# Turning whole tiles and keeping two sets of gathered rows in a cross-feature network with a tower

### Which function is being tuned?

```python
e = jnp.stack([tbl_0[ids[:, 0]], tbl_1[ids[:, 1]], ..., tbl_31[ids[:, 31]]], axis=1)   # (1024, 32, 16)
x0 = e
xk = x0
outs = []
for W in (W0, W1, W2):                      # (32, 32, 64), (32, 64, 64), (32, 64, 64)
    xk = jax.nn.relu(jnp.einsum('bmd,bhd,mhk->bkd', x0, xk, W))
    outs.append(jnp.sum(xk, axis=2))
z = jnp.concatenate(outs, axis=1)           # (1024, 192)
h = jnp.concatenate([z, dense_ctx], axis=1) # (1024, 208)
h = jnp.maximum(h @ W_top1 + b_top1, 0.0)   # 512
h = jnp.maximum(h @ W_top2 + b_top2, 0.0)   # 256
y = h @ W_top3
```

### What does the change do?

The rows of a tile are transposed as they are, in four blocks of 8 fields by 16 dims, once per tile: the partition of the result is (field, dim), its column the sample. ScalarE copies them to `lines`, and five DMAs store them for all four pairs at once, in pieces of 512 bytes. `x4` is read back from `wheel` by four DMAs per pair (that of pair 0 is still transposed). `rows` has two slots, and the gathers run two pairs further ahead (GATHER_LEAD). The rotations of `xb` go by 1 field and steps of 8, in place of 4 and steps of 1, and so do the weights; the last block of layer 1 uses 128 partitions in place of 32. The wait of GpSimd for the spread of the rows becomes one for the turn of the tile before the last.

```diff
 L1_TILES = L1_FULL + 1
 SLOTS = 5
-STORES = 5
-WHEEL = STORES * FIELDS
+EIGHTS = 4
+STORES = EIGHTS + 1
+WHEEL = P128 + FIELDS // EIGHTS
+ROW = DIM * P128
+GATHER_LEAD = 2
 DVE_PAIRS = 3
 MT = FIELDS // 4
...
         ids_sb = sb("ids_sb", [P128, FIELDS], I32)
-        rows = sb("rows", [P128, FIELDS, DIM])
+        rows = sb("rows", [P128, 2, FIELDS, DIM])
         ids0_sb = sb("ids0_sb", [P128, FIELDS], I32)
         ids_wide = sb("ids_wide", [P128, PICKED * P128], I32)
         ids_low = sb("ids_low", [P128, PICKED], I32)
-        rows4 = sb("rows4", [P128, DIM, 4, FIELDS])
+        rows4 = sb("rows4", [P128, DPP, 4, FIELDS])
+        lines = sb("lines", [P128, 2 * EIGHTS - 1, P128])
         ident = sb("ident", [P128, P128])
         x4 = sb("x4", [P128, 2, COLS])
...
 
-        wheel = nc.dram_tensor("wheel", (PPT, WHEEL, COLS), F32, kind="Internal").ap()
+        wheel = nc.dram_tensor("wheel", (2, WHEEL, ROW), F32, kind="Internal").ap()
 
 
...
             return t % SLOTS, 16 * (t // SLOTS + 1)
+
+        def wait_x4(eng, t):
+
+            if t == 0:
+                eng.wait_ge(x0_ready, 1)
+            else:
+                eng.wait_ge(x4_loaded[t % 2], 16 * 4 * (t // 2 + t % 2))
+
+        def wait_gathered(eng, tile):
+
+            if tile == 0:
+                eng.wait_ge(gathered0, 16 * (FIELDS - PICKED))
+                eng.wait_ge(picked_stored, len(banks))
+            else:
+                for c in range(PPT):
+                    eng.wait_ge(gathered[c], 16 * TPC * tile)
+
+        def turn_at(p, g):
+
+            if p == PPT + 1:
+                return 1 if g == 1 else None
+            tile = (p + 2) // PPT
+            return tile if g == 2 and (p + 2) % PPT == 0 and 2 <= tile < TILES else None
...
 
-                s, j = t % SLOTS, t % PPT
-                sp.wait_ge(wheel_stored[j % 2], 16 * STORES * (t // 2 + 1))
+                s = t % SLOTS
                 for v0, loaded, product in ((0, low_loaded[s], GROUPS - 1), (GROUP, top_loaded[s], GROUPS)):
 
                     if t >= SLOTS:
                         sp.wait_ge(z_ready[1], GROUPS * (t - SLOTS) + product)
-                    src = wheel[j, 4 * v0:, :]
-                    src = bass.AP(src.tensor, src.offset, [[COLS, P128], [4 * COLS, GROUP], [1, COLS]])
+                    src = wheel[t // PPT % 2, v0:, COLS * (t % PPT):]
+                    src = bass.AP(src.tensor, src.offset, [[ROW, P128], [ROW, GROUP], [1, COLS]])
                     sp.dma_start(xb[:, s, v0:v0 + GROUP, :], src).then_inc(loaded, 16)
 
-            def store_fields(t):
-
-                j = t % PPT
-                sp.wait_ge(x4_ready, t + 1)
+            def load_x4(t):
+
+                wait(sp, z1_ready, 2 * (t - 2) + 2)
+                src = wheel[t // PPT % 2, 0:FIELDS, COLS * (t % PPT):COLS * (t % PPT + 1)]
+                for q in range(4):
+                    sp.dma_start(x4[QUAD * q:QUAD * (q + 1), t % 2, :], src).then_inc(x4_loaded[t % 2], 16)
+
+            def store_lines(tile):
+
+                slot = tile % 2
+                if tile >= 2:
+                    for t in range(PPT * (tile - 2), PPT * (tile - 1)):
+                        s, loads = load_of(t)
+                        sp.wait_ge(low_loaded[s], loads)
+                        sp.wait_ge(top_loaded[s], loads)
+                    for t in (PPT * (tile - 1) - 2, PPT * (tile - 1) - 1):
+                        wait_x4(sp, t)
+                rows_b = FIELDS // EIGHTS
                 for b in range(STORES):
 
-                    first = b % 4
-                    sp.dma_start(wheel[j, FIELDS * b:FIELDS * (b + 1), :], x4[first:first + FIELDS, j % 2, :])\
-                        .then_inc(wheel_stored[j % 2], 16)
+                    count = EIGHTS if b < EIGHTS else 1
+                    sp.wait_ge(lines_ready, 2 * tile + (1 if b in (0, EIGHTS) else 2))
+                    dst = wheel[slot, FIELDS * b:, :]
+                    dst = bass.AP(dst.tensor, dst.offset, [[P128, P128], [rows_b * ROW, count], [1, P128]])
+                    sp.dma_start(dst, lines[:, b % EIGHTS:b % EIGHTS + count, :]).then_inc(wheel_stored[slot], 16)
+
+            def wait_stored(tile):
+
+                sp.wait_ge(wheel_stored[tile % 2], 16 * STORES * (tile // 2 + 1))
 
             def step(tile, j):
                 t = PPT * tile + j
 
+                if t == PPT:
+                    store_lines(1)
                 if in_range(t):
-                    store_fields(t)
-                    load_xb(t)
-
-                c = (j + 2) % PPT
-                nxt = tile + (1 if j < 2 else 2)
-                if 2 <= nxt < TILES:
-                    sp.wait_ge(gathered[c], 16 * TPC * (nxt - 1))
-                    load_ids(nxt, c)
-
+                    if j == 0:
+                        wait_stored(tile)
+                    if t < SLOTS:
+                        load_xb(t)
+                    if t > 0:
+                        load_x4(t)
+                    if t >= SLOTS:
+                        load_xb(t)
+                if turn_at(t, 2):
+                    store_lines(turn_at(t, 2))
+
+                nxt = tile + 2
+                if nxt < TILES:
+                    sp.wait_ge(gathered[j], 16 * TPC * (nxt - 1))
+                    load_ids(nxt, j)
+
+            store_lines(0)
             steps(step)
             sp.wait_ge(y_ready, 2)
...
-                if not isinstance(tile, int) or tile > 1:
-                    pool.wait_ge(rows_spread, PPT * tile)
+                wait(pool, tile_turned, tile - 1)
 
                 pool.sem_inc(gather_let_go, 1)
                 for n in range(TPC * c, TPC * (c + 1)):
                     pool.indirect_dma_start(
-                        out=rows[:, n, :], out_offset=None, in_=tables[n],
+                        out=rows[:, tile % 2, n, :], out_offset=None, in_=tables[n],
                         in_offset=bass.IndirectOffsetOnAxis(ap=ids_sb[:, n:n + 1], axis=0),
                     ).then_inc(gathered[c], 16)
...
 
                     wait(pool, l1_done, t - 1)
                     pool.tensor_tensor(z1[:, slot, 0:L1_FULL, :],
                                        x4[:, slot, :].unsqueeze(1).broadcast_to([P128, L1_FULL, COLS]),
                                        xb[:, s, 0:L1_FULL, :], ALU.mult).then_inc(z1_ready, 1)
                     pool.wait_ge(top_loaded[s], loads)
-                    pool.tensor_tensor(z1[0:FIELDS, slot, L1_FULL, :], x4[0:FIELDS, slot, :],
-                                       xb[0:FIELDS, s, L1_FULL, :], ALU.mult).then_inc(z1_ready, 1)
-                if not isinstance(tile, int) or tile + 1 < TILES:
-                    gather(tile + 1, j)
+                    pool.tensor_tensor(z1[:, slot, L1_FULL, :], x4[:, slot, :], xb[:, s, L1_FULL, :], ALU.mult)\
+                        .then_inc(z1_ready, 1)
+                ahead = PPT * (tile + 1) + j + GATHER_LEAD
+                if ahead < PPT * TILES:
+                    gather(ahead // PPT, ahead % PPT)
                 for n in range(2):
                     lag = 4 + 2 * n
                     i, jj = tile + (j - lag) // PPT, (j - lag) % PPT
                     if not isinstance(i, int) or 0 <= i < TILES:
                         dim_sum(n, i, jj)
 
+            for c in range(GATHER_LEAD):
+                gather(1, c)
             steps(step)
 
 
         @block.scalar
         def _(act):
-            def spread_rows(tile, pairs=range(PPT)):
-
-                first = isinstance(tile, int) and tile == 0
-                if first:
-                    act.wait_ge(gathered0, 16 * (FIELDS - PICKED))
-                    act.wait_ge(picked_stored, len(banks))
-                else:
-                    for c in range(PPT):
-                        act.wait_ge(gathered[c], 16 * TPC * tile)
...
-                    nc.scalar.activation(rows4[:, dims, :, :], src.broadcast_to([P128, DPP, 4, FIELDS]), ACT.Copy)\
-                        .then_inc(rows_spread, 1)
+            def copy_lines(tile, part):
+
+                act.wait_ge(tile_turned, tile + 1)
+                if tile > 0:
+                    act.wait_ge(wheel_stored[(tile - 1) % 2], 16 * STORES * ((tile - 1) // 2 + 1))
+                a, n = (0, EIGHTS) if part == 0 else (EIGHTS, EIGHTS - 1)
+                nc.scalar.activation(lines[:, a:a + n, :].rearrange("p f b -> p (f b)"), turned[:, 0:n * P128],
+                                     ACT.Copy).then_inc(lines_ready, 1)
 
             def relu(n, tile, jj, done, done_at, sums, halves):
...
 
-            def to_sbuf(p, tile, j):
-
-                slot = j % 2
-                act.wait_ge(pair_turned, p + 1)
-
-
-                wait(act, z1_ready, 2 * (p - 2) + 2)
-                if p >= PPT:
-                    s, loads = load_of(p - PPT)
-                    act.wait_ge(top_loaded[s], loads)
-                nc.scalar.activation(x4[:, slot, :], turned[:, :], ACT.Copy).then_inc(x4_ready, 1)
-
```

(131 more changed lines are left out.)

3 lines of the change are left out of this document (removed).

### What did one profiled run look like?

One profiled execution on the slowest core, in us unless ns is written; L12 is line 12 of the kernel. 1 busy time (PEld: TensorE's weight loads), 2 busy tenths in 40 slices (PEclk: granted clock), 3 DMA queues, 4 the chain that ended last, 5 costly groups with the idle time before them and its releaser, 6 DMA issues.

```text
span 682.1 us, 8795 instructions
## 1 busy us (share of the span) xinstructions
PE 628.8 (92%) x3226; PEld 273.1 (40%) x3226; DVE 590.3 (87%) x293; ACT 352.3 (52%) x594; POOL 477.5 (70%) x383
## 2 busy tenths in 40 slices
PE   7869979979999899979999899979998899999998
PEld 6734533423433334423343334423443334333453
DVE  5567969978999899978998999969997999999920
ACT  0504745474555655484555555385545555554522
POOL 7778388888888788887888788877887543520210
PEclk9988989998999999989999999979999899999999
DMA  9577173424444444414444444433443444400000
GB/s 298 139 239 242 49 245 84 141 91 130 144 147 147 147 147 148 146 40 130 146 142 132 146 147 147 147 100 105 137 128 120 143 143 143 143 0 1 2 1 0
DMA packets 55277, 85.75 MB, mean 126 GB/s; under 512 B 12177, under 2 KB 16225, under 8 KB 55106
## 3 DMA queue, kind: packets, MB, share of 16 engines
q1 hardware_dynamic: 47650, 83.22, 36.4%
q0 software_dynamic: 7584, 1.96, 3.3%
HBM read 74.66 MB, written 10.49 MB: 125 GB/s over the span
## 4 chain that ended last, share of the span: by engine, by line
DVE 27%; POOL 20%; PE 18%; issue 15%; DMA 11%; ACT 7%; SPq 1%; ACTq 0%; DVEq 0%; POOLq 0%
DVE z L603 24%; POOL rows L328 13%; PE acc_l L731 9%; DMA rows<-tbl,ids_sb 4%; DMA xb<-wheel 4%; POOL z L383 3%; ACT rows L415 3%; PE acc_l L742 2%; DMA wheel<-x 2%; PE acc_l L716 2%; POOL z L387 2%; POOL zacc L343 2%; SPq L296 1%; ACT xk L438 1%; PE xk L696 1%
## 5 line engine op out<-in xcount | busy, mean ns | idle before, releaser
L603 DVE TENSOR_TENSOR z<-xb,xk 128x2048 f32<-128x2048 f32 x256 | 564.5, 2278 | 50.9 <-ACT xk L438 22.4
L731 PE MATMUL acc_l<-z,w_sb 128*64 128x512 f32 x1920 | 448.8, 609 | 31.0 <-DVE z L603 30.4
L328 POOL DMA_INDIRECT rows<-tbl,ids_sb x224 | 216.5, 967 | 74.1 <-issue 73.5
L731 PEld LDWEIGHTS acc_l<-z,w_sb 128*64 128x64 f32 x1920 | 152.3, 139 | 265.0 <-issue 264.4
L383 POOL TENSOR_TENSOR z<-x,xb 128x2048 f32<-128x2048 f32 x29 | 132.3, 4561 | 50.2 <-DMA xb<-wheel 50.1
L442 ACT ACTIVATE xk<-r 32x512 f32<-32x512 f32 x256 | 151.6, 592 | 15.3 <-DVE z L603 11.5
L424 ACT ACTIVATE r<-acc_l 64x256 f32<-64x256 f32 x72 | 27.3, 380 | 174.0 <-PE acc_l L716 157.3
L716 PE MATMUL acc_l<-z,w_sb 128*64 128x256 f32 (+1 forms) x640 | 90.7, 395 | 10.9 <-DVE z L618 7.2
L716 PEld LDWEIGHTS acc_l<-z,w_sb 128*64 128x64 f32 (+1 forms) x640 | 49.9, 139 | 74.7 <-issue 60.5
L438 ACT ACTIVATE xk<-r 64x512 f32<-64x512 f32 x128 | 76.2, 596 | 6.1 <-DVE z L603 3.6
L343 POOL TENSOR_TENSOR zacc<-zacc,r 128x512 f32<-128x512 f32 (+1 forms) x32 | 41.0, 1282 | 45.9 <-ACT r L428 30.7
(11 more groups left out here) (63 smaller groups left out, 158.5 us busy)
## 6 DMA issues: line engine op xcount, KB each, us to landing
xb<-wheel SPq DMA_DIRECT2D x64, 1024.0 KB, 5.9
wheel<-x SPq DMA_DIRECT2D x160, 64.0 KB
rows<-tbl,ids_sb POOLq DMA_INDIRECT x224
xb<-pack SPq DMA_DIRECT2D x1, 1152.0 KB, 10.1
w_sb<-w_cin SPq DMA_DIRECT2D x2, 512.0 KB, 9.0
ids_wide<-ids_picked SPq DMA_DIRECT2D x1, 640.0 KB, 5.0
xb<-pack SPq DMA_DIRECT2D x1, 640.0 KB, 7.3
ids_wide<-ids_picked SPq DMA_DIRECT2D x1, 576.0 KB, 6.0
```

The lines of the kernel that those rows point to most:

```text
L328: pool.indirect_dma_start(out=rows[:, n, :], out_offset=None, in_=tables[n], in_offset=bass.IndirectOffsetOnAxis(ap=ids_sb[:, n:n + 1], ax ...
L603: nc.vector.tensor_tensor(z[:, n, g % 2, :, :], xb[:, s, v0:v0 + GROUP, :], xk[n][:, u, :].unsqueeze(1).broadcast_to([P128, GROUP, COLS]), ...
L731: last = nc.tensor.matmul(acc[bank][HID * n:HID * (n + 1), :], weights[n][:, k, :], z[:, n, g % 2, v, :], start=k == 0, stop=k == 2 * MT - 1)
```

### What were the times without the change?

| | |
|---|---|
| median of 3 runs | 683.58 us (679.94 to 684.76) |
| the profiled execution: its time | 683.95 us |
| its span | 682.1 us |
| TensorE (PE) busy, matmuls | 628.8 us, 92% |
| VectorE (DVE) busy | 590.3 us, 87% |
| GpSimd (POOL) busy | 477.5 us, 70% |
| ScalarE (ACT) busy | 352.3 us, 52% |
| DMA | 85.75 MB in 55277 packets, mean 126 GB/s |
| indirect DMAs of `rows` (L328), x224 | 216.5 us busy on GpSimd |
| products of layers 2 and 3 (L603), x256 | 564.5 us busy on VectorE |

### What was predicted before the run?

The prediction took the tile-to-tile turn, ScalarE waiting for the last gather, to hold the pace at 18.75 us a pair, with GpSimd the limit afterwards. Sum: 683.6 - 22 + 9, about 671 us, range 656 to 685 us.

### What happened to the run time?

Run time went up by 2.0%.

The kernel after takes 696.5 us (695.98 to 697.86, 4 runs), the one before 684.02 us (679.94 to 684.76, 4 runs): a ratio of 1.0198, with a 95% interval of 1.0155 to 1.0241. The forecast was 671 us.

The account below looks back on a forecast made before the run.

Parts of the forecast that it names:

- 22 us won at the turns from tile to tile: ScalarE's wait for a tile's last gather goes: 0.72 us per pair for 20 pairs, 0.91 for the last eight.
- 9 us lost at the start: Sixteen more gathers before GpSimd's first pair of products take 20 us against 11 us of slack; about 9 us lost.
- the first store of a whole tile costs a little more or nothing: At the start, storing the first whole tile was said to add little or nothing; no figure in the sum.
- small and off the path: The x4 copy of every pair was to turn into small DMAs off the path; no cost given.
- The pace of 18.03 us a pair: Until its gathers end, GpSimd keeps all its work and becomes the limit: 18.03 us per pair, from 18.75.
- The strongest way to the other side: GpSimd's late start delays later gathers and tile turns on TensorE; 9 us grow to 27: 690 us. Slower by over 1%: 0.12.

Follow-up runs that it names:

- the reads of the wheel made fast: Kernel after, with xb and x4 read from 2 KB pieces lying behind one another instead of 8 KB apart, other rows, only timed: 690.47 us.

### Why was the prediction wrong?

The forecast was 671 us: 684 less 22 us won at the turns from tile to tile, plus 9 us lost at the start. The kernel after takes 696.5 us.

- **The main cause: tile 1 comes late, once, and everything waits for it.** The kernel after transposes tile 1 (pairs 4 to 7) at 86.45 us, but its copy on ScalarE stands in the list behind layer 1's relu and the spreads of the same step, and comes at 101.22 us, although ScalarE sat idle for 8.1 us just before that relu, 6.0 of them after the transposes had ended. That is 12.9 us more from transposes to copy than before. Behind the copy, the store of the tile, its reads and GpSimd's product follow in series: 21.7 us from copy to product, where it took 10.5 before, 11.2 us more. VectorE waits 30.2 us where it had waited 5.1. With ScalarE's copy put ahead of that relu and nothing else changed, the kernel took 683.5 us (13 us less); with tile 1 also transposed a step earlier, 673.5 us (23 us less), since the longer chain then runs while GpSimd is still busy with its gathers.
- **The step that failed** was the half sentence that the first store of a whole tile costs a little more or nothing. The sum has no term for it, and it cost about 24 us (12.9 and 11.2). The first part is a place in the order: before, ScalarE waited for pair 4's transpose in step 4 and copied it at 78.16 us; after, the copy of the tile that holds pair 4 is in step 5. The prediction looked at what ScalarE no longer does, and not at where its remaining work stands. The second part is the chain from copy to product. The prediction called the DMAs that read `x4` back small and off the path; for the first pair of tile 1 they were on it. From the issue of the reads to the product it took 15.8 us in place of 6.4; with the DMAs of `x4` issued ahead of those of `xb` it took 10.1 us, and with the reads of the wheel made fast 9.1 us.
- **ScalarE keeps its order.** The Trainium skill, page "PSUM — Partial Sum Buffer", section "Engine vs sequencer instructions", says that the queues of ScalarE, VectorE and GpSimd are strict FIFO. The trace agrees: with 14.1 us between the end of the transposes (87.11) and the copy, the copy never passed the relu ahead of it.
- **The gain was right.** 22 us were forecast from the end of ScalarE's wait for gathers. From the same product to the end of the last one VectorE needs 532.7 us in place of 553.7: 21.0 us. The pace of 18.03 us a pair, forecast from GpSimd's work, came out at 18.05 between 200 and 500 us, with GpSimd full (298.3 of 300 us); where the pattern repeats it is 18.2, a little above the forecast.
- **The cost of the gathers ahead (9 us) was right in size, and hidden behind another one.** The sixteen gathers were forecast to push the end of GpSimd's first pair of products to about 89.4 us; it was 89.68. VectorE's products of step 6 do start 9.8 us late, but in the kernel after that number is a coincidence: their start was 10.2 us late already in the block before (78.24 against 68.09), by the reads of the wheel. With the sixteen gathers put behind GpSimd's first product, the kernel still took 696.6 us. With the reads of the wheel made fast, that block was as early as before the change (68.68), but the products of step 6 stayed at 96.79 us, since then TensorE waited 7.5 us for GpSimd's product. Two delays of about 10 us lay side by side, and taking away either one uncovers the other; a run without both wasn't made. With tile 1 turned early the stall is gone and the gathers do set the start: GpSimd goes from a gather to the product of pair 4 at 98.38 us, 9.7 us later than before the change, VectorE is 11.1 us late there (111.80 against 100.72), and it wins 21.7 us from there to its last product. That run took 673.5 us, close to the sum of 671.
- **The strongest way to the other side** that was named, 690 us by GpSimd's late start that makes the tiles' turns stall again, was not it: between 200 and 500 us VectorE is busy 97% of the time, and TensorE waits only 5.0 us for gathers.
- **The slower reads were not priced at all.** The change puts the rows of the wheel 8 KB apart, and a read of `xb` lands after 8.6 us in place of 5.9. This could have been the larger mistake: that distance alone, in stores and reads, makes the kernel before 44 us slower. In the kernel after, slow reads cost at most 6 us (690.5 us with the reads faster than they had ever been, in a kernel that reads other rows and was only timed), and none once tile 1 comes early (673.6 against 673.5 us). The profiles give the reason, which wasn't tried by itself: before, read, product, gathers and spread of rows followed one another at each tile; the change gives the gathers two pairs of lead, and the read no longer sits in a chain that ends in VectorE.

### What carries over to other kernels?

When an operation moves from every step to once per group, look up on each engine, in program order, what now stands ahead of its first instance while the stages fill: here one place in ScalarE's list cost 13 us, and the longer chain behind it another 11, together more than the 21 us that the change won. A DMA that is off the path in the steady part can be on it for the first group. Read the gain from the steady part and the loss from the start separately, by the time at which one and the same product starts in both traces. And where a delay seems to cost nothing when removed, look for a second one of the same length beside it.

### What did the runs show of the hardware that was not expected?

- **The distance between rows in HBM.** The kernel before, with 2 KB pieces whose rows lie 8 KB apart in place of 2 KB: a DMA of 1 MB lands after 9.0 us in place of 5.9, with as many bytes and one packet more, and the kernel takes 726.5 us in place of 682.3. The stores were spread out with the reads. The Trainium skill, page "DMA: Bandwidth & Descriptors", section "Latency and other measured facts", has, for copies between tensors in HBM, less bandwidth at row pitches of large powers of two: 207 GB/s at 512 KiB, its smallest, and 164 at 2 MiB. It doesn't reach down to these runs, which show slower reads at 8 KB; whether it is the power of two or the distance as such wasn't tried.
- **Pieces that touch are joined.** Four pieces of 2 KB a partition that lie end to end, in place of 8 KB apart, brought the packets of the whole run from 71595 to 47019, the landing of 1 MB from 8.6 to 4.8 us, and the DMA share from 0.71 to 0.47 between 200 and 500 us. The rows also moved closer together, so it isn't shown how much of the faster landing is the joining.
- **Small DMAs right behind large ones take longer to issue.** In the kernel after, the four small DMAs of `x4` right behind 2 MB of `xb` took 4.58 us to issue at 108.11 us; at 128.69 us, over 9 us after the last large read was issued, four took 1.71 us. With the reads made fast, four behind the same 2 MB took 2.00 us. What holds up the issue isn't shown.
